# An attention and mixture-of-experts layer: plan columns shifted in their row, ScalarE's rounds written out, the output begun in another place

## The edit

Inside `plan_row` the columns ROW0, ROW1 and NEED are moved by two places, so that the loads of eight that begin at pair 8n + 6 begin at multiples of eight of the row; the plan is copied in three pieces, and the waits on `plan_back` count three. VectorE's round holds the gate of pairs 8n to 8n + 7 and the product of the pair one behind, so that its loads begin at pair 8n. ScalarE's loops are written out as ten rounds. `start_output` moves into ScalarE's first stage, and `rms_rows(1)` ahead of `normalise(2)`.

```diff
         def plan_of(column, first, n):
+            first = first + column * P + (NP - ROWS_AHEAD if column >= ROW0 else 0)
             if isinstance(first, int):
-                return plan_row[0:1, column * P + first:column * P + first + n]
-            return plan_row[0:1, bass.ds(first + column * P, n)]
+                return plan_row[0:1, first:first + n]
+            return plan_row[0:1, bass.ds(first, n)]
...
             rows_T(0)
             rms_rows(0)
-            for r in range(1, BATCHES):
-                normalise(r)
-                rows_T(r)
+            normalise(1)
+            rows_T(1)
+            start_output(0)
+            rms_rows(1)
+            normalise(2)
+            rows_T(2)
+            normalise(3)
+            rows_T(3)
             keep_ranks(0)
-            rms_rows(1)
             rms_rows(2)
             rms_rows(3)
             pad_rows_behind(act, E // 2, E)
+            start_output(1)
             keep_ranks(1)
+            start_output(2)
             keep_ranks(2)
+            start_output(3)
             keep_ranks(3)
...
-            def pairs(i0, i1):
-                with act.Fori(i0, i1) as it:
-                    act.reg_load(row_reg, plan_of(ROW1, it * NP + ROWS_AHEAD, NP))
-                    act.reg_load(need_reg, plan_of(NEED, it * NP + ROWS_AHEAD, NP))
-                    for q in range(NP):
-                        step(it, q + 1)
+            def pairs(it):
+                n = min(NP, PAIRS - ROWS_AHEAD - it * NP)
+                act.reg_load(row_reg[0:n], plan_of(ROW1, it * NP + ROWS_AHEAD, n))
+                act.reg_load(need_reg[0:n], plan_of(NEED, it * NP + ROWS_AHEAD, n))
+                for q in range(NP):
+                    step(it, q + 1)
+                    if q < n:
                         load_rows(act, half_reg, (q + ROWS_AHEAD) % NP, 1, row_reg[q], need_reg[q])
...
-            pairs(0, 4)
+            for it in range(4):
+                pairs(it)
             act.wait_ge(weighing, 2)
             act.activation(dlt[:], dlt[:], ACT.Exp).then_inc(weighing, 1)
             act.activation(lg[:], lg[:], ACT.Exp).then_inc(weighing, 1)
-            pairs(4, LOOPS - 1)
...
+            for it in range(4, LOOPS):
+                pairs(it)
             for g in range(2):
                 for w in range(2):
                     qk(0, g, w)
-            for r in range(BATCHES):
-                start_output(r)
             v_in(0, 0)
...
             def pairs(it):
-                n = NP if it + 1 < LOOPS else NP - 1
-                dve.reg_load(e0_reg[0:n], plan_of(E0, it * NP + 1, n))
-                dve.reg_load(e1_reg[0:n], plan_of(E1, it * NP + 1, n))
+                dve.reg_load(e0_reg, plan_of(E0, it * NP, NP))
+                dve.reg_load(e1_reg, plan_of(E1, it * NP, NP))
                 for q in range(NP):
-                    tile_HW(it, q)
-                    if q < n:
-                        tile_G(it, q, 1, e0_reg[q], e1_reg[q])
+                    if it + q > 0:
+                        tile_HW(it, q - 1)
+                    tile_G(it, q, 0, e0_reg[q], e1_reg[q])
```

More of the change, by code:

```diff
@@ L171, in layer @@
         plan = sb("plan_s", [P, PLAN_COLS])
-        plan_row = sb("plan_row", [1, PLAN_COLS * P], I32)
+        plan_row = sb("plan_row", [1, PLAN_COLS * P + NP], I32)
         level_i = sb("level_i", [P, 1], I32)
@@ L337, in _ @@
             pad_rows_behind(sp, 0, E // 2)
-            sp.wait_ge(plan_back, 2)
+            sp.wait_ge(plan_back, 3)
             sp.sem_inc(tiles_done, U - 4)
@@ L734, in _ @@
             pe.wait_ge(tables_loaded, 16 * NTABLES)
-            pe.wait_ge(plan_back, 2)
+            pe.wait_ge(plan_back, 3)
             def step(it, q):
@@ L928, in _ @@
             half_reg = act.alloc_register("act_half")
-            act.wait_ge(plan_back, 2)
+            act.wait_ge(plan_back, 3)
             act.reg_load(row_reg[0:ROWS_AHEAD], plan_of(ROW1, 0, ROWS_AHEAD))
@@ L1168, in plan_in_row @@
                 dve.wait_ge(plan_ps, 1)
-                dve.tensor_copy(plan_row[:, 0:4 * P], big[0:1, 1, 512:1024]).then_inc(plan_back, 1)
-                dve.tensor_copy(plan_row[:, 4 * P:5 * P], big[0:1, 1, 0:P]).then_inc(plan_back, 1)
+                dve.tensor_copy(plan_row[:, 0:2 * P], big[0:1, 1, 512:512 + 2 * P]).then_inc(plan_back, 1)
+                shift = NP - ROWS_AHEAD
+                dve.tensor_copy(plan_row[:, 2 * P + shift:4 * P + shift], big[0:1, 1, 512 + 2 * P:1024]).then_inc(plan_back, 1)
+                dve.tensor_copy(plan_row[:, 4 * P + shift:5 * P + shift], big[0:1, 1, 0:P]).then_inc(plan_back, 1)
             def make_tables():
@@ L1358, in pairs @@
             def pairs(it):
-                n = NP if it + 1 < LOOPS else NP - 1
-                dve.reg_load(e0_reg[0:n], plan_of(E0, it * NP + 1, n))
-                dve.reg_load(e1_reg[0:n], plan_of(E1, it * NP + 1, n))
+                dve.reg_load(e0_reg, plan_of(E0, it * NP, NP))
+                dve.reg_load(e1_reg, plan_of(E1, it * NP, NP))
                 for q in range(NP):
-                    tile_HW(it, q)
-                    if q < n:
-                        tile_G(it, q, 1, e0_reg[q], e1_reg[q])
[L1368 to L1371, removed]
+                    if it + q > 0:
+                        tile_HW(it, q - 1)
+                    tile_G(it, q, 0, e0_reg[q], e1_reg[q])
+            dve.wait_ge(plan_back, 3)
             pairs(0)
@@ L1392, in _ @@
             pairs(9)
+            tile_HW(LOOPS - 1, NP - 1)
             pick_weights(3)
```

## What the kernel has to compute

```python
xn = layernorm(x)
# attention; scores at col <= row + 1 are masked
q, k, v = xn @ wq + bq, xn @ wk + bk, xn @ wv + bv
attn = softmax(where(col <= row + 1, -1e9, q @ k.T / sqrt(128)))
attention = (attn @ v) @ wo + bo
# experts
t = xn * rsqrt(mean(xn * xn) + 1e-5) * norm_scale
g = t @ gate_w.T + gate_b
vals, idx = top_k(g, 4);  w = softmax(vals)
h = t @ w1[e].T + b1[e]                      # for each expert e of the token
glu, lin = min(h[::2], 7), clip(h[1::2], -7, 7)
y = (glu * sigmoid(1.702 * glu) * (lin + 1)) @ w2[e].T + b2[e]
out = x + attention + (xn + sum over e of w_e * y_e)
```

## The kernel as it stood

| | |
|---|---|
| time, median of 3 runs | 576.71 us (573.09 to 579.59) |
| the profiled execution's own time | 574.6 us |
| its span | 572.8 us |
| mean granted TensorE clock | 0.796 |
| PE busy | 373.1 us (65%) |
| DVE busy | 292.2 us (51%) |
| ACT busy | 212.3 us (37%) |
| POOL busy | 252.3 us (44%) |

### Profiler output for the unedited kernel

How to read it: one execution, slowest core, us unless ns; L and a number is a source line. 1 busy time by engine, 2 the same in 40 slices (tenths; PEclk the granted TensorE clock), 3 DMA queues, 4 the chain that set the end, 5 groups by cost and what they waited for, 6 DMA issues and landing times. The chain is left out here.

```text
span 572.8 us, 9863 instructions
## 1 busy us (share of the span) xinstructions
PE 373.1 (65%) x2213; PEld 314.7 (55%) x2214; DVE 292.2 (51%) x1064; ACT 212.3 (37%) x506; POOL 252.3 (44%) x283
## 2 busy tenths in 40 slices
PE   4646447546257575766556365665728999898993
PEld 2535336446257464656556364555506768576782
DVE  6877824534643443554335355365524545646455
ACT  1457023213123235415243242432594454454540
POOL 3177777777777200000275007772017754771000
PEclk9658658757777878867868777677978999999995
DMA  7996675636547464644567265573101111221111
GB/s 215 388 382 216 192 224 157 194 96 192 162 128 215 125 174 116 170 119 124 146 167 201 60 167 155 166 213 107 56 1 52 52 46 29 55 53 32 38 56 37
DMA packets 95239, 78.45 MB, mean 137 GB/s; under 512 B 11714, under 2 KB 85859, under 8 KB 95075
## 3 DMA queue, kind: packets, MB, share of 16 engines
q1 hardware_dynamic: 73186, 54.96, 31.7%
q0 software_dynamic: 8192, 16.79, 10.1%
q10 hardware_dynamic: 13824, 6.30, 4.0%
HBM read 44.39 MB, written 33.62 MB: 136 GB/s over the span
## 5 line engine op out<-in xcount | busy, mean ns | idle before, releaser
L465 POOL DMA_INDIRECT slots<-tt,pos x128 | 125.2, 978 | 59.0 <-issue 37.5
L484 POOL DMA_INDIRECT tt<-ys,back x64 | 61.9, 967 | 177.1 <-issue 146.2
L718 PE MATMUL big<-prob,wx 128*128 128x128 f32 x640 | 117.2, 343 | 12.2 <-issue 8.4
L718 PEld LDWEIGHTS big<-prob,wx 128*128 128x128 f32 x640 | 108.6, 256 | 14.9 <-issue 10.1
L728 PE MATMUL mid<-w_s,probT 128*128 x320 | 70.8, 360 | 69.7 <-DVE probT L1355 68.5
L728 PEld LDWEIGHTS mid<-w_s,probT 128*128 128x128 f32 x320 | 59.4, 261 | 76.7 <-issue 76.1
L1355 DVE SCALAR_TENSOR_TENSOR probT<-prob 128x256 f32<-128x256 f32 x80 | 34.1, 426 | 125.7 <-issue 101.9
L903 ACT ACTIVATE prob<-big,bias_s 128x256 f32<-128x256 f32 x80 | 37.9, 474 | 154.4 <-PE big L707 143.7
L1345 DVE TENSOR_SCALAR prob<-big,b_s 128x128 f32<-128x128 f32 x160 | 55.3, 346 | 55.7 <-PE big L718 54.7
L707 PE MATMUL big<-ident,xg 128*128 128x128 f32 x160 | 42.6, 358 | 57.6 <-DMA xg<-slots 57.3
L484 POOL DMA_INDIRECT fetched_s<-ys,back x64 | 60.8, 950 | 27.8 <-issue 27.5
(11 more groups left out here) (199 smaller groups left out, 446.6 us busy)
## 6 DMA issues: line engine op xcount, KB each, us to landing
wx<-w SPq DMA_DIRECT2D x160, 128.0 KB, 2.5
ys<-fetched_s SPq DMA_DIRECT2D x4, 2560.0 KB
ys<-ye SPq DMA_DIRECT2D x40, 256.0 KB, 2.6
xg<-slots SPq DMA_DIRECT2D x80, 64.0 KB, 2.0
xg<-slots ACTq DMA_DIRECT2D x80, 64.0 KB, 1.8
xs<-x SPq DMA_DIRECT2D x4, 512.0 KB, 5.1
w_s<-w SPq DMA_DIRECT2D x1, 2048.0 KB, 10.0
slots<-tt,pos POOLq DMA_INDIRECT x128, 2.3
```

Source lines behind the costliest of these rows:

```text
L465: pool.indirect_dma_start(slots, bass.IndirectOffsetOnAxis(pos[:, n:n + 1], 0), tt[:, n // K, :], None).then_inc(scattered[h], 16)
L484: pool.indirect_dma_start(fetched_row(4 * i + j), None, ys, bass.IndirectOffsetOnAxis(back[:, n:n + 1], 0))\
L718: last = pe.matmul(big[:, pair % 2, at:at + P], wx[:, 2 * pair + i, P * w:P * w + P], xgT[:, pair % 2, P * i:P * i + P], start=True, stop= ...
```

## Expected

It took ScalarE's output starts behind the rounds and engine stops in the rounds' chain of pairs, chiefly ScalarE's edges, as the bounds. 577 - 12 (output) - 32 (rounds) + 1.5 (later start) = 534 us, range 515 to 554.

## On the chip

The kernel now needs 9.8% less time.

The changed kernel takes 519.98 us (median of 4 runs, 519.15 to 522.56) against 577.4 us (median of 4 runs) for the kernel before, a ratio of 0.9021 (95% interval 0.8958 to 0.9085), which is 56.5 us of 577.4 us.

The account below looks back on a forecast made before the run.

Parts of the forecast that it names:

- ScalarE's two terms: In the expert rounds: 28 us from shorter stands at nine edges and 11.5 us from about nine fewer table loads.
- the discount: On the rounds' gains: only two thirds of 48 us counted, 32 us.
- Output begun early: Behind the rounds: ScalarE's 32 output starts, 12.39 us in one piece, leave the chain; counted as 12 us.
- ScalarE's edge: At nine round edges: ScalarE's 4.83 us stand falls to TensorE's 1.72 us, 3.1 us each, 28 us.
- Table loads: In ScalarE's second loop: written out, about nine of 11 table loads go, at 1.28 us each, 11.5 us.
- The loop's branch: At a round's edge: ScalarE's 4.83 us stand was put on register loads and loop branch; no separate size.
- SyncE: left out of the gain: In the rounds: SyncE's issues named, with the row loads, only as limiting the pace next; no gain counted.
- VectorE, 9 us: At nine round edges: VectorE's 2.66 us stand falls to TensorE's 1.72 us, about 0.9 us each, 9 us.
- the product's new place: In VectorE's rounds: the product's move behind the gate keeps the order of work; given nothing.
- Two thirds of 48 us for overlap: In the rounds: 32 us counted, because two engines' stops overlap and SyncE's issues and row loads limit next.
- A later start: Before the rounds: three other output starts between the kept ranks may delay first pairs 1 to 2 us; 1.5 us added.
- The way to the slower side: Early starts delay kept ranks and plan some 10 us, register loads cost as before, row loads bind: about 583 us; slower 0.02.

## Review

### Why the prediction came out right, and where its steps missed

The main cause is the place in the plan's row from which the engines load their registers, and through it SyncE and VectorE. With the loads moved to multiples of eight and nothing else done the kernel was 39.4 us faster (ratio 0.9318), of 56.5 us for the whole change (0.9021). The prediction had 534 us in a range of 515 to 554 us; 519.98 us lies in it, near its lower end, and partly by luck: ScalarE's two terms, 39.5 us before the discount, brought little, while SyncE, priced at nothing, and VectorE, priced at 9 us, brought most.

- **Output begun early, 12 us: held.** It was forecast from the 12.39 us that ScalarE's 32 starts ran in one piece behind the rounds. From the end of the rounds to the end of the span the trace is 11.7 us shorter (163.8 to 152.1 us), and with the starts alone put back the kernel was 11.3 us slower than the changed one, give or take 8. The traces agree among themselves: with the starts early this stretch was 149.8 to 152.1 us in five kernels, with the starts late 163.8 us before and 166.7 us with only the loads moved.
- **ScalarE's edge, 28 us before the discount: missed.** The step took ScalarE's 4.83 us of idle time at an edge for a stop of the chain and gave nearly 60% of the rounds' sum to it. With ScalarE's loads alone put back off the multiples of eight, it stood 4.24 us at an edge again, yet the kernel was only 3.7 us slower, inside the error. Its last copy out, the end of the rounds, began at 368.7 us against 368.4 us, though its first product came 4.2 us earlier, so a cost of some 4 us isn't ruled out; 28 us is. Beside ScalarE's stop SyncE had its own: at the edge read with the columns unshifted, TensorE waited for rows that SyncE issued 4.2 us after ScalarE's of the same pair.
- **Table loads, 11.5 us: missed.** With ScalarE's loops back the nine loads were back, at 1.28 us each, and the kernel was 3.9 us slower, give or take 6, loops included. At the five edges with table loads SyncE waited for ScalarE's copy out behind them and stood some 0.95 us longer, 4.8 us in all; the rest of the loads seems to hide while SyncE loads its registers and rows are on their way. The Trainium skill, ScalarE: Activation LUTs, "What ACT_TABLE_LOAD costs", has 1283 ns for the load, and the traces agree: 1283 ns. It adds some 1.38 us of draining to a switch; here six loads ahead of Silu had 0.1 us of idle time before them in all, so the trace decides for the 1.28 us.
- **The loop's branch: a small part at most.** The step put the loop into ScalarE's 4.83 us. Written out, but with its loads off the multiples of eight, ScalarE still stood 4.24 us; in the loop, with its loads on them, 2.52 us: the loads are most of it. The Trainium skill, Advanced Engine Details and Errata, "Control Flow Timing", has about 108 ns for a compare-and-branch; no row here shows a branch by itself.
- **SyncE: left out of the gain.** The step named it only as what limits the pace next. Two of its four loads at an edge began off a multiple of eight. In the kernel before it stood 5.58 us at an edge without table loads and 6.5 to 6.7 us at the five with them; in the changed kernel 3.26 us, and 5.59 us with the columns alone unshifted. Nine edges at 2.3 us make 21 us; with the columns unshifted the kernel was 18.4 us slower. ScalarE's share of that, run apart, was 3.7 us, inside the error; that the rest is SyncE's follows by subtraction, as its loads weren't put back alone. SyncE's issues don't count as busy and it has no row among the engines; its stop shows only as a gap between two DMA issues.
- **VectorE, 9 us: right mechanism, too small.** The price of 0.9 us an edge came from an edge of 2.66 us that lies behind an operation of 1.22 us, and from TensorE's 1.72 us. At edges behind an operation of 0.18 us VectorE stood 3.70 us before and 1.69 us after, 2.0 us less, 18 us at nine edges, and with its rounds alone put back the kernel was 15.5 us slower. The prediction gave the product's new place nothing, and the sequence of gates and products is indeed the same; that place is what lets these loads begin at multiples of eight. They also begin one pair earlier, and no run has one without the other.
- **Two thirds of 48 us for overlap, 32 us: too strong.** The rounds ended 40.3 us earlier. The discount was for the overlap of stops and for SyncE's pace; the stops overlap indeed (ScalarE's beside SyncE's), but SyncE's own stop shrank with the same change.
- **A later start, 1.5 us: open.** The first product came 5.1 us later. 3.8 us of that lie in the making of the plan (VectorE's first step of it at 56.30 us for 52.49 us), which came that late too in the kernel with only the loads moved (55.95 us) and not in the one with ScalarE's loads off the multiples of eight (52.77 us), output early in the latter: it doesn't go with the early output. The other 1.3 us are net of the shorter register loads ahead of the first product (idle 3.53 us before, 1.48 us after), so the starts may have cost some 3 us, an estimate. Whether a late start reaches the end of the rounds isn't shown: the one kernel that started 4.2 us earlier and ended with the changed one also had ScalarE's loads off the multiples of eight.
- **The way to the slower side, 583 us: it didn't come, and its sum isn't shown.** 577 + 10 us is 587 us, and 575 us once the 12 us of the output are taken off.

The four parts undone one by one (columns, VectorE's rounds, ScalarE's loops, output) make 18.4 + 15.5 + 3.9 + 11.3 = 49.1 us, within the errors of 56.5 us; the two of the loads make 33.9 us undone and 39.4 us done alone. TensorE's granted clock rose as well, in the rounds from 0.76 to 0.84 (0.81 with only the loads moved); how much of the gain goes through it wasn't run apart.

### What to carry to other kernels

Price a stop at a loop's edge from an edge with nothing running over it, and ask for each engine, the DMA-issuing one too, how long it stands there: gaps between its issues are all that the profile shows of it. Here the longest stop among engines that hand each other work counted, and shortening another brought little: test the engine whose data ends the wait (here "DMA xg<-slots") before the one with the most visible idle time. Lay out tables that are loaded into registers so that each load of eight begins at a multiple of eight entries.

### What the runs showed of the hardware

A register load of eight 4-byte entries costs about 1.0 to 1.2 us more where it begins off a multiple of eight in its row than on one: SyncE 5.59 against 3.26 us for four loads, two of them moved; VectorE 3.70 against 1.69 us for two; ScalarE, in its loop, 4.83 against 2.52 us for two. It showed at 8n + 6 and at 8n + 1. Whether the beginning counts or the crossing of a multiple of eight, and what it is for shorter loads, these runs don't tell.
